# A vision tower on eight cores: variance and first tokens move off VectorE, and the causal mask is added on the diagonal blocks alone

## The chip, the cores and the metric

The kernel runs on one Trainium2 chip, on all 8 cores at once, each with 16 of the 128 images. There is one launch, the cores exchange nothing, and the time is the device time of the slowest core in microseconds. A core has TensorE (PE, with its weight loads as PEld), VectorE (DVE), ScalarE (ACT), GpSimd (POOL) and the queue that issues its transfers (SP).

## The reference, cut to what matters

```python
reduce_feats = x.mean((3, 5))...            # tokenizer: mean of each 4x4 patch
q  = _ln(reduce_feats, ln_q_w, ln_q_b) @ Wq.T
kv = _ln(unf, ln_kv_w, ln_kv_b) @ Wkv.T     # unf: all 16 pixels of a patch
attn = softmax(einsum('bhpd,bhpnd->bhpn', q * scale, k))
h = reduce_feats + einsum('bhpn,bhpnd->bhpd', attn, v) @ proj_w.T + proj_b
h = h + linear_attention(layernorm(h))
# causal attention, 256 tokens, 4 heads of 16
scores = einsum('bhtd,bhsd->bhts', q, k) / sqrt(16)
scores = where(tril, scores, -1e30); att = softmax(scores)
# then a mixture of 8 experts, the two best of each token
```

The layer norm of every pixel needs a mean and a variance over 64 channels. The causal attention of 256 tokens per image is worked in blocks of 128 by 128 tokens: in a row of scores the block on the diagonal needs the triangle of -1e30, the block left of it needs nothing.

## The kernel before, in words

There are four stages, each a set of five engine programs written out by hand: the tokenizer `a`, the linear attention `b`, the causal attention `c` and the experts `d`. Two lists of letters (`first_schedule`, `second_schedule`) say in which order the slices of the stages stand in every engine's stream. Engines go through their streams in order and meet at semaphores alone. Between `a` (with the first half of `b`) and the rest there is one barrier.

The tokenizer takes the 16 images in 8 pairs (`t`), a pair filling the 128 partitions with 2x64 channels. Step `t` has 8 slots `p` of 512 pixels. In slot `p` PE makes the keys of chunk `p` of pair `t` into one of two banks (L554) and the values of a chunk of pair `t-1` or `t-2` into another of two (L558); DVE multiplies keys by queries (L650 `a_prod`), values by weights (L658 `a_vw`) and sums the latter over a patch (L666 `a_ag`). The two banks for keys mean that PE can be one chunk ahead of DVE.

In the same slots the rest of the pair is handed round. For pair `t+1` the 16 pixels of a patch are summed by POOL (L244 to L261, the sums lie in `SUM`), PE forms their mean (L482), DVE subtracts it (L635 `a_cen`, slot 2), ACT squares (L348 `a_csq`), PE averages (L482, slot 3, the mean of squares of the query norm), ACT takes logarithm and exponential (L355, L369), POOL multiplies (L267 `a_xn`), ACT scales (L383), PE projects (slot 7) and ACT copies to `a_q` (L389). For the pixels PE forms means (slot 4) and means of squares (slot 6, L510) into banks `pMU` and `pEX`; ACT squares the mean (L395 `MSQ`) and DVE subtracts it (L642, slot 7, `pixel_var`) into `VAR`; ACT clips it at zero (L401, `variance_guard`), and takes logarithm and exponential in slots 3 and 4 of the next step. For pair `t-1` there are logits (PE L537, slot 1), DVE's scaling and maximum (slot 2), POOL's shift (L273), ACT's exponential (L415), DVE's sum and reciprocal (slot 3), and POOL's weights (L281, L288), which PE spreads over channels (L576, even slots) into banks `pB0` and `pEX`, and ACT copies (L407 `a_wbc`). Bank `pEX` serves both the spread weights and the means of squares, so the spread of slot 0 waits for the variance to be out of it.

For pair `t-3`, slot 0: PE projects the attended values into the upper half of bank `pM`, and DVE adds bias and patch sums into `h1` (L672, `h1_sum`), the first tokens. PE's mean of slot 1 waits for that.

The causal attention takes the images in 4 groups of 4. A group has 12 units `n`: units 0 to 3 (a head each) score the first 128 tokens of the four images against themselves, units 4 to 11 score the second 128 tokens of two images against all 256. A unit is one bank of 512 columns: PE multiplies an identity by the mask table in bf16 (L1523), which starts the sum, and adds the scores in fp32 (L1530 in units 0 to 3, L1535 in the others). DVE takes the maximum, ACT the exponential with its sum, DVE the reciprocal, POOL the division, PE transposes, DVE or ACT copies, PE multiplies by the values. In the mask table of units 4 to 11 two blocks of four are zeros.

## Time and profile before

| what | value |
|---|---|
| median of 3 runs | 555.57 us (553.34 to 556.95) |
| profiled execution | 552.23 us |
| its span, slowest core (core 1) | 550.4 us |
| spans of all cores | 547.8 to 550.4 us |
| mean granted TensorE clock | 0.941 to 0.952 |
| PE busy | 469.1 us, 85% |
| DVE busy | 381.7 us, 69% |
| ACT busy | 291.7 us, 53% |
| POOL busy | 275.6 us, 50% |

The tokenizer runs from the start to about 210 us, the linear attention follows to about 260 us, the causal attention to about 400 us and the experts to the end. In the rows, each line of a timeline is one instruction or a run of equal ones, with its start, its duration, the engine, the line of the kernel, what it writes and reads, and in brackets the idle time of its engine ahead of it and who ended it. Instructions of one engine overlap by some 0.08 us at their ends, so what one takes of its engine is the distance of two starts. An fp32 matmul has two records.

### The profile page before, as it was taken

To read this page: it belongs to the slowest core of one execution; us is meant where nothing else is said; L and a number is where in the kernel's file an instruction comes from. 1 tells how busy PE (TensorE), PEld (TensorE's weight loads), DVE (VectorE), ACT (ScalarE), POOL (GpSimd) and SP (SyncE) were. 2 spreads that over 40 slices of the span, in tenths; PEclk is the share of its full clock that TensorE was granted. 3 is DMA by queue.
4 is the path that set the end of the run, shared out by engine and by line. 5 is a ranking of instruction groups with operands and counts; after the bars stand their busy time and mean duration, and the time that the engine had idled before them with its cause. 6 is when DMAs were issued, how large, how long until landed. Compare 5 with 4: busy or idle time off the path is not lost. (4 is left out here: it accounts for less than half of the span.)

```text
span 550.4 us, 11268 instructions; the slowest of 8 cores (547.8 to 550.4 us)
## 1 busy us (share of the span) xinstructions
PE 469.1 (85%) x4076; PEld 278.6 (51%) x4076; DVE 381.7 (69%) x728; ACT 291.7 (53%) x690; POOL 275.6 (50%) x255
## 2 busy tenths in 40 slices
PE   1789999999998785847697999999578799999997
PEld 1344555555453343744666778777433344444443
DVE  2555899999999685788678695987565655445453
ACT  3456665766733443653457677586663434344342
POOL 0047687568311421785345365655573644566551
PEclk9999999999999796776899999999988989999999
DMA  8980041240000001101021011029201425767600
GB/s 215 346 294 2 2 154 60 98 154 1 2 2 1 2 1 36 58 1 39 10 81 29 2 39 39 21 48 212 59 0 30 97 63 123 158 139 146 127 20 20
DMA packets 17943, 40.39 MB, mean 73 GB/s; under 512 B 6880, under 2 KB 7136, under 8 KB 16864
## 3 DMA queue, kind: packets, MB, share of 16 engines
q1 hardware_dynamic: 17888, 39.67, 27.8%
q8 instruction: 33, 0.54, 0.4%
q14 instruction: 22, 0.18, 0.1%
HBM read 34.29 MB, written 1.18 MB: 64 GB/s over the span
## 5 line engine op out<-in xcount | busy, mean ns | idle before, releaser
L2165 PE MATMUL bank<-h,d_wsb 64*128 64x512 f32 x176 | 89.3, 635 | 10.3 <-DVE d_hidden L2223 7.4
L2120 ACT ACTIVATE d_silu<-bank 128x512 f32<-128x512 f32 x88 | 52.4, 597 | 78.4 <-PE bank L2166 73.8
L1322 POOL TENSOR_TENSOR c_pr<-c_pr,c_rsum 128x512 f32<-128x512 f32 x48 | 50.3, 1049 | 58.6 <-DVE c_rsum L1762 58.3
L1434 ACT ACTIVATE c_pr<-bank,c_mx 128x128 f32<-128x128 f32 (+1 forms) x128 | 52.6, 431 | 41.0 <-DVE c_mx L1755 40.8
L2166 PE MATMUL bank<-d_gate_slots,d_wsb 64*128 64x512 f32 x128 | 66.0, 636 | 0.0
L2223 DVE TENSOR_TENSOR d_more_hidden<-d_silu,bank 128x512 f32<-128x512 f32 x56 | 38.4, 686 | 37.4 <-ACT d_silu L2120 37.3
L407 ACT ACTIVATE a_wbc<-bank 128x512 f32<-128x512 f32 x64 | 34.7, 594 | 40.7 <-PE bank L576 40.7
L650 DVE TENSOR_TENSOR a_prod<-bank,a_q 128x512 f32<-128x512 f32 x64 | 43.7, 684 | 13.9 <-PE bank L554 13.3
L2165 PEld LDWEIGHTS bank<-h,d_wsb 64*128 64x128 f32 x176 | 30.0, 191 | 45.0 <-issue 17.8
L2098 POOL TENSOR_TENSOR d_gate_slots<-h,d_gate_slots 128x512 f32<-128x512 f32 x32 | 41.3, 1302 | 11.1 <-DMA d_gate_slots<-gate_lines 11.1
L1755 DVE TENSOR_REDUCE c_mx<-bank 128x2 f32<-128x512 f32 (+1 forms) x48 | 32.5, 681 | 20.2 <-PE bank L1535 14.2
L658 DVE TENSOR_TENSOR a_vw<-bank,a_wbc 128x512 f32<-128x512 f32 x64 | 43.2, 675 | 3.6 <-PE bank L558 2.7
L2089 POOL TENSOR_TENSOR d_more_hidden<-d_more_hidden,d_gate_slots 128x512 f32<-128x512 f32 x18 | 22.7, 1273 | 42.9 <-DVE d_more_hidden L2223 42.8
L666 DVE TENSOR_REDUCE a_ag<-a_vw 128x32 f32<-128x512 f32 x64 | 43.1, 675 | 0.0
L576 PE MATMUL bank<-a_wt,a_csb 64*64 64x512 f32 x256 | 42.4, 600 | 0.0
L2223 DVE TENSOR_TENSOR d_hidden<-d_silu,bank 128x512 f32<-128x512 f32 x32 | 21.9, 686 | 29.0 <-ACT d_silu L2120 29.0
L1549 PE MATMUL bank<-c_csb,c_pr 128*128 128x128 f32 x192 | 29.9, 278 | 9.8 <-ACT c_pts L1442 4.6
L558 PE MATMUL bank<-a_x,a_w_value 64*64 64x256 f32 x256 | 33.6, 390 | 1.4 <-DVE a_vw L658 1.4
L554 PE MATMUL bank<-a_x,a_w_key 64*64 64x256 f32 x256 | 32.1, 379 | 2.7 <-DVE a_vw L658 2.7
L273 POOL TENSOR_TENSOR a_ls<-a_lg,a_mx 128x512 f32<-128x512 f32 x8 | 8.5, 1058 | 48.7 <-DVE a_mx L682 48.7
L1535 PE MATMUL bank<-c_kr,c_qh 128*128 128x256 f32 x128 | 32.8, 379 | 0.0
L558 PE MATMUL bank<-a_early,a_w_value 64*64 64x256 f32 x256 | 32.6, 382 | 0.0
(240 smaller groups left out, 1160.5 us busy)
## 6 DMA issues: line engine op xcount, KB each, us to landing
a_x<-in_x SPq DMA_DIRECT2D x4, 2048.0 KB, 13.6
d_gate_slots<-gate_lines SPq DMA_DIRECT2D x16, 512.0 KB, 8.7
a_early<-in_x SPq DMA_DIRECT2D x3, 2048.0 KB, 28.1
d_gate_slots<-gate_lines SPq DMA_DIRECT2D x16, 252.0 KB
a_early<-in_x SPq DMA_DIRECT2D x4, 512.0 KB, 10.2
c_qh<-c_qc SPq DMA_DIRECT2D x16, 128.0 KB, 2.3
h<-c_ft SPq DMA_DIRECT2D x16, 128.0 KB, 2.4
d_gate_slots<-gate_lines SPq DMA_DIRECT2D x8, 168.0 KB
```

The costliest lines, as they stand in the source:

```text
L558: last_v = nc.tensor.matmul(pV[j % 2][out_rows, o], w_value[rows, out_rows], patch_row(X[tv % BUFFERS][rows], 2 * g + r), start=True, stop ...
L576: last = nc.tensor.matmul(dst[out_rows, :], csb[rows, a:a + 64], WT[t % 2][rows, :], start=True, stop=True)
L650: nc.vector.tensor_tensor(by_patch(products_of(CHUNKS * t + p)), by_patch(pK[p % 2][:]), over_pixels(Q[t % 2][:, 32 * p:32 * p + 32]), ALU ...
L658: nc.vector.tensor_tensor(VW[j % 2][:], pV[j % 2][:], WBC[j % 4][:], ALU.mult).then_inc(S["vw_ready"], 1)
L666: nc.vector.tensor_reduce(AG[t % 2][:, 32 * g:32 * g + 32], by_patch(VW[j % 2][:]), AX.X, ALU.add).then_inc(S["ag_ready"], 1)
L1322: nc.gpsimd.tensor_tensor(p, p, each(RSUM[n % 4][:, 0:segments], 512 // segments), ALU.mult).then_inc(S["probs_ready"], 1)
L1434: last = nc.scalar.activation(PR[n % 4][:, o], pS[n % 3][:, o], ACT.Exp, bias=MX[n % 3][:, b:b + 1], accum_out=SUM[n % 4][:, b:b + 1])
L2098: nc.gpsimd.tensor_tensor(gates, F2[u][:], gates, ALU.mult).then_inc(S["xg_ready"], 1)
L2120: nc.scalar.activation(SG[k][:], pH1[own(t, n)][:], ACT.Silu).then_inc(S["silu_ready"], 1)
L2165: nc.tensor.matmul(pH1[own(t, n)][:], wsb[gate_rows, cols], F2[u][gate_rows, :], start=True, stop=True)
L2166: last = nc.tensor.matmul(third(t, n)[:], wsb[up_rows, cols], gated[up_rows, :], start=True, stop=True)
L2223: nc.vector.tensor_tensor(HG[(UNITS * t + n) % RING][:], SG[g % 2][:], third(t, n)[:], ALU.mult).then_inc(S["hh_ready"], 1)
```

## The change

The subtraction of the variance moves to POOL, and since POOL does not read a bank, ACT first copies the means of squares out of `pEX` into `VAR` (`copy_squares`, ahead of `q_copy` in slot 7); POOL subtracts in slot 1 of the next step, and ACT's clip moves from slot 7 to slot 2 of the next step. The first tokens are made by ACT (bank plus bias into `h1`, slot 0) and POOL (adds the patch sums, slot 1). DVE loses both. PE's waits on `var_ready` become waits on `var_copied`, and its wait on `h1_ready` one on `h1_copied`.

In the causal attention's units 4 to 11 the mask matmul writes the two diagonal blocks alone (256 columns in place of 512), and the two score matmuls of 256 columns each become four of 128.

```diff
+        def variance(t):
+            pool.wait_ge(S["var_copied"], t + 1)
+            pool.wait_ge(S["msq_ready"], t + 1)
+            nc.gpsimd.tensor_tensor(VAR[:], VAR[:], MSQ[:], ALU.subtract).then_inc(S["var_ready"], 1)
+        def h1_sum(t):
+            pool.wait_ge(S["h1_copied"], t + 1)
+            rows = h1[:, NPATCH * t:NPATCH * (t + 1)]
+            nc.gpsimd.tensor_tensor(rows, rows, SUM[t % 5][:], ALU.add).then_inc(S["h1_ready"], 1)
...
+                if p == 1:
+                    if has(t):
+                        variance(t)
+                    if has(t - 3):
+                        h1_sum(t - 3)
...
+        def copy_squares(t):
+            act.wait_ge(S["stats_ready"], t + 1)
+            wait(act, "sdp_ready", t)
+            nc.scalar.activation(VAR[:], pEX[:], ACT.Copy).then_inc(S["var_copied"], 1)
+        def h1_copy(t):
+            act.wait_ge(S["pj_mm"], t + 1)
+            nc.scalar.activation(h1[:, NPATCH * t:NPATCH * (t + 1)], pM[:, 256:512], ACT.Identity,
+                                 bias=proj_bias16[:]).then_inc(S["h1_copied"], 1)
...
-            wait(pe, "h1_ready", t - 3)
+            wait(pe, "h1_copied", t - 3)
...
-            wait(pe, "var_ready", t)
+            wait(pe, "var_copied", t)
...
-                wait(pe, "var_ready", min(t + 3, PAIRS))
+                wait(pe, "var_copied", min(t + 3, PAIRS))
...
-            nc.vector.tensor_tensor(VAR[:], pEX[:], MSQ[:], ALU.subtract).then_inc(S["var_ready"], 1)
...
-            nc.vector.scalar_tensor_tensor(h1[:, NPATCH * t:NPATCH * (t + 1)], pM[:, 256:512], proj_bias16[:], SUM[t % 5][:],
-                                           ALU.add, ALU.add).then_inc(S["h1_ready"], 1)
...
-            nc.tensor.matmul(pS[n % 3][:], ident_b[:], mask_b[:, min(part, 1), :], start=True, stop=False)
+            if part == 0:
+                nc.tensor.matmul(pS[n % 3][:], ident_b[:], mask_b[:, 0, :], start=True, stop=False)
+            else:
+                nc.tensor.matmul(diagonal(pS[n % 3][:]), ident_b[:], diagonal(mask_b[:, 1, :]), start=True, stop=False)
...
-                    last = nc.tensor.matmul(pS[n % 3][:, 256 * i:256 * i + 256], q[:, i, o + 128:o + 256], k[i][:, o:o + 256],
-                                            start=False, stop=(i == 1))
+                    for kb in range(2):
+                        m = 256 * i + 128 * kb
+                        last = nc.tensor.matmul(pS[n % 3][:, m:m + 128], q[:, i, o + 128:o + 256], k[i][:, o + 128 * kb:o + 128 * kb + 128],
+                                                start=False, stop=(i == 1 and kb == 1))
```

The order on ACT through one step of the tokenizer, from the weights of slot 6 on, stood so before (`a_wbc` are the copied weights, `a_xa` and `a_q` the query's affine and copy, `a_sdp` the clip, `a_early` squares of pixels, `a_csq` to `a_lnv` squares and logarithms):

```order
L407 ACTIVATE a_wbc<-bank 128x512 x2
L383 ACTIVATE a_xa<-a_xn,a_wsb,a_lnq_w 128x256
L389 ACTIVATE a_q<-bank 128x256
L401 ACTIVATE a_sdp<-a_var 128x512
L407 ACTIVATE a_wbc<-bank 128x512 x2
L343 ACTIVATE a_early<-a_early 128x1024 x3
L407 ACTIVATE a_wbc<-bank 128x512 x2
L348 ACTIVATE a_csq<-a_cen 128x256
L415 ACTIVATE a_ex<-a_ls 128x512
L355 ACTIVATE a_lnq<-bank,a_eps 128x256
L362 ACTIVATE a_lnv<-a_sdp,a_eps 128x512
```

and with the change, on the same engine and in the same place, so:

```order
L437 ACTIVATE a_wbc<-bank 128x512 x2
L401 ACTIVATE a_xa<-a_xn,a_wsb,a_lnq_w 128x256
L419 ACTIVATE a_var<-bank 128x512
L407 ACTIVATE a_q<-bank 128x256
L437 ACTIVATE a_wbc<-bank 128x512 x2
L424 ACTIVATE h<-bank,a_proj_bias 128x256
L361 ACTIVATE a_early<-a_early 128x1024 x3
L437 ACTIVATE a_wbc<-bank 128x512 x2
L366 ACTIVATE a_csq<-a_cen 128x256
L445 ACTIVATE a_ex<-a_ls 128x512
L431 ACTIVATE a_sdp<-a_var 128x512
L373 ACTIVATE a_lnq<-bank,a_eps 128x256
```

Two instructions are new (`a_var<-bank` and `h<-bank`), and the clip `a_sdp` has moved from behind `a_q` to ahead of the query's logarithm.

On POOL, one step of the tokenizer from the patch sums on was before:

```order
L258 TENSOR_TENSOR a_pool<-a_pool 128x512
L261 TENSOR_TENSOR a_sum<-a_pool 128x256
L273 TENSOR_TENSOR a_ls<-a_lg,a_mx 128x512
L281 TENSOR_TENSOR a_er<-a_ex,a_rstd 128x512
L288 TENSOR_TENSOR a_wt<-a_er,a_rz 128x512
L267 TENSOR_TENSOR a_xn<-a_cen,a_rsq 128x256
```

and is now, on that engine from the same place:

```order
L258 TENSOR_TENSOR a_pool<-a_pool 128x512
L261 TENSOR_TENSOR a_sum<-a_pool 128x256
L267 TENSOR_TENSOR a_var<-a_var,a_msq 128x512
L273 TENSOR_TENSOR h<-h,a_sum 128x256
L285 TENSOR_TENSOR a_ls<-a_lg,a_mx 128x512
L293 TENSOR_TENSOR a_er<-a_ex,a_rstd 128x512
L300 TENSOR_TENSOR a_wt<-a_er,a_rz 128x512
L279 TENSOR_TENSOR a_xn<-a_cen,a_rsq 128x256
```

The two new ones stand between the patch sums and the shift of the logits.

## Rows read from the trace of the kernel before

**Rows 1.** Busy us by stretch: PE, PEld, DVE, ACT, POOL; granted clock, transfers' share, GB/s.
```profile
80.00:100.00 20.00, 18.64 (x272) 10.47 (x268) 18.64 (x33) 13.32 (x23) 13.84 (x14) 1.00 0.34 122
...
180.00:200.00 20.00, 14.98 (x108) 7.89 (x109) 14.14 (x32) 10.22 (x19) 6.46 (x8) 0.83 0.00 1
...
240.00:260.00 20.00, 12.90 (x54) 8.80 (x56) 16.30 (x32) 6.46 (x19) 13.40 (x14) 0.58 0.12 27
...
320.00:340.00 20.00, 19.65 (x174) 15.84 (x170) 14.91 (x33) 16.25 (x61) 12.68 (x13) 1.00 0.24 54
```
**Rows 2.** Timeline of DVE in steps 2 and 3 of the tokenizer.
```profile
58.84 0.69 DVE L650 TENSOR_TENSOR a_prod<-bank,a_q 128x512 f32<-128x512 f32 x1 [0.74 <-PE bank L554]
...
65.58 0.69 DVE L650 TENSOR_TENSOR a_prod<-bank,a_q 128x512 f32<-128x512 f32 x1
...
76.50 0.69 DVE L642 TENSOR_TENSOR a_var<-bank,a_msq 128x512 f32<-128x512 f32 x1 [0.45 <-PE bank L510]
77.94 0.69 DVE L650 TENSOR_TENSOR a_prod<-bank,a_q 128x512 f32<-128x512 f32 x1 [0.74 <-PE bank L554]
...
81.52 0.47 DVE L672 SCALAR_TENSOR_TENSOR h<-bank,a_proj_bias,a_sum 128x256 f32<-128x256 f32 x1
81.92 0.68 DVE L650 TENSOR_TENSOR a_prod<-bank,a_q 128x512 f32<-128x512 f32 x1
...
85.02 0.68 DVE L650 TENSOR_TENSOR a_prod<-bank,a_q 128x512 f32<-128x512 f32 x1
...
97.37 0.69 DVE L650 TENSOR_TENSOR a_prod<-bank,a_q 128x512 f32<-128x512 f32 x1 [0.74 <-PE bank L554]
```
**Rows 3.** Timeline of PE in the tokenizer, its start and steps 2 to 4.
```profile
30.21 0.65 PE L482 MATMUL bank<-a_sum,a_csb 64*64 64x256 f32 x4 [0.83 <-DVE a_sum L700]
...
64.50 0.38 PE L554 MATMUL bank<-a_x,a_w_key 64*64 64x256 f32 x2
...
83.71 0.38 PE L554 MATMUL bank<-a_early,a_w_key 64*64 64x256 f32 x2
...
86.53 0.43 PE L482 MATMUL bank<-a_csq,a_csb 64*64 64x256 f32 x2 [0.93 <-ACT a_csq L348]
...
93.94 1.93 PE L510 MATMUL bank<-a_early,a_csb 128*32 128x256 f32 x32 [0.43 <-ACT a_wbc L407]
```
**Rows 4.** Timeline of ACT in step 3 of the tokenizer.
```profile
89.17 0.42 ACT L369 ACTIVATE a_rsq<-a_lnq 128x256 f32<-128x256 f32 x1
...
92.72 1.09 ACT L407 ACTIVATE a_wbc<-bank 128x512 f32<-128x512 f32 x2 [1.17 <-PE bank L576]
```
**Rows 5.** Timeline of POOL in step 3 of the tokenizer.
```profile
85.18 1.06 POOL L273 TENSOR_TENSOR a_ls<-a_lg,a_mx 128x512 f32<-128x512 f32 x1 [4.43 <-DVE a_mx L682]
87.08 1.28 POOL L281 TENSOR_TENSOR a_er<-a_ex,a_rstd 128x512 f32<-128x512 f32 x1 [0.84 <-ACT a_ex L415]
...
89.95 0.75 POOL L267 TENSOR_TENSOR a_xn<-a_cen,a_rsq 128x256 f32<-128x256 f32 x1
```
**Rows 6.** Timeline of DVE at the start and the end of the tokenizer.
```profile
27.21 0.69 DVE L642 TENSOR_TENSOR a_var<-bank,a_msq 128x512 f32<-128x512 f32 x1 [1.50 <-PE bank L510]
27.82 2.33 DVE L700 TENSOR_REDUCE a_sum<-a_x 128x64 f32<-128x1024 f32 x2
...
210.42 0.48 DVE L672 SCALAR_TENSOR_TENSOR h<-bank,a_proj_bias,a_sum 128x256 f32<-128x256 f32 x1 [1.22 <-PE bank L482]
```
**Rows 7.** Timeline of ACT at the end of the tokenizer.
```profile
211.05 0.84 ACT L966 ACTIVATE b_qkv<-bank,b_rstd 128x256 f32<-128x256 f32 x2 [5.37 <-DVE b_rstd L1147]
```
**Rows 8.** Chain that ended last, in the causal attention's fourth group: start, us, what.
```profile
368.62 0.89 PE bank L1530 x8
...
369.94 0.21 PE bank L1523
370.16 0.86 PE bank L1535 x4
```
**Rows 9.** Timeline of DVE in the causal attention's second group.
```profile
311.53 0.69 DVE L1755 TENSOR_REDUCE c_mx<-bank 128x2 f32<-128x512 f32 x1 [2.43 <-PE bank L1535]
```

More of the change, by code:

```diff
@@ L99 @@
            "var_ready sdp_ready rstd_ready logit_ready max_ready shift_ready exp_ready z_ready rz_ready "
-           "wt_ready h1_ready").split()
+           "wt_ready h1_ready h1_copied var_copied").split()
 VALUE_ORDER = [0, 4, 1, 5, 2, 6, 3, 7]
@@ L318, in gpsimd @@
             yield from step(t)
+        h1_sum(PAIRS - 1)
     def scalar(act, prepare_next):
@@ L426, in scalar @@
         q_copy(0)
-        variance_guard(0)
+        copy_squares(0)
         def step(t):
@@ L434, in step @@
                     copy_weights(tv, j + 1)
+                if p == 0 and has(t - 3):
+                    h1_copy(t - 3)
                 if p == 0 and has(t + 1):
@@ L443, in step @@
                     exponent(t - 1)
+                if p == 2 and has(t):
+                    variance_guard(t)
                 if p == 3:
@@ L459, in step @@
                 if p == 7 and has(t + 1):
+                    copy_squares(t + 1)
                     q_copy(t + 1)
-                    variance_guard(t + 1)
                 yield
@@ L466, in scalar @@
             yield from step(t)
+        h1_copy(PAIRS - 1)
     def tensor(pe, prepare_next):
@@ L635, in q_centre @@
             nc.vector.tensor_tensor(CEN[:], SUM[t % 5][:], pM[:, 0:256], ALU.subtract).then_inc(S["cen_ready"], 1)
-        def pixel_var(t):
-            dve.wait_ge(S["stats_ready"], t + 1)
-            dve.wait_ge(S["msq_ready"], t + 1)
-            wait(dve, "sdp_ready", t)
-            nc.vector.tensor_tensor(VAR[:], pEX[:], MSQ[:], ALU.subtract).then_inc(S["var_ready"], 1)
         def products(t, p):
@@ L667, in value_sums @@
                                     ALU.add).then_inc(S["ag_ready"], 1)
-        def h1_sum(t):
-            dve.wait_ge(S["pj_mm"], t + 1)
-            nc.vector.scalar_tensor_tensor(h1[:, NPATCH * t:NPATCH * (t + 1)], pM[:, 256:512], proj_bias16[:], SUM[t % 5][:],
-                                           ALU.add, ALU.add).then_inc(S["h1_ready"], 1)
         def scaled_logits(t):
@@ L710, in vector @@
         next(prepare, None)
-        pixel_var(0)
         first_sums(1, 2)
@@ L719, in step @@
                     scaled_logits(t - 1)
-                if p == 7 and has(t + 1):
-                    pixel_var(t + 1)
                 if has(t):
@@ L732, in step @@
                     value_sums(before, last)
-                if p == 0 and has(t - 3):
-                    h1_sum(t - 3)
                 yield
@@ L739, in vector @@
             yield from step(t)
-        h1_sum(PAIRS - 1)
     return Stage(sync, gpsimd, scalar, tensor, vector, signals=S)
@@ L1509, in tensor, with diagonal @@
         pe.wait_ge(S["consts_loaded"], 64)
+        def diagonal(ap):
+            return ap.rearrange("p (i k c) -> p i k c", i=2, k=2)[:, :, 1, :]
         def scores(t, u, n):
```

## The prediction

> **What bounds the kernel now.** I read the busy time by stretch first, since the change touches two stages. In the tokenizer's steady part PE and DVE are both busy 18.64 of 20 us at the full clock; in the middle of the causal attention PE is busy 19.65 of 20 and DVE 14.91 [rows 1]. So the next question is who waits for whom in one step of the tokenizer. There a step is 97.37 - 77.94 = 19.43 us, from the product of slot 7 to the next one [rows 2]. DVE stands still twice in it, 0.45 us ahead of the variance and 0.74 us ahead of the product behind it, both times for PE; PE stands still twice as well, 0.93 us ahead of the query's mean of squares in slot 3, for what DVE started with `a_cen`, and 0.43 us ahead of the means of squares in slot 6, for ACT's copy of the weights [rows 3]. Put together it is a loop: DVE without a pause from the product of slot 7 to `a_cen` of slot 2 (some 8 us), ACT's square, then PE without a pause but the 0.43 us to the keys of slot 7 (some 11 us), and DVE again. The reader is to see that a piece of DVE work is worth its time in the first part and nothing in the second, where DVE waits anyway.
>
> **The variance.** It lies in the second part. Its 0.69 us ends a wait and is followed by a wait [rows 2]; without it the product of slot 7 waits for the same keys, some 1.9 us (77.94 less the 76.05 at which DVE is free) in place of 0.74. I take 0 for a steady step. The bank `pEX` is now freed by ACT: it copies 512 columns in 0.54 us (a pair takes 1.09 [rows 4]) against DVE's 0.69, and has nothing to do in that place, so the spread of slot 0 starts no later. The first variance is another matter. DVE waited 1.50 us for it at 27.21 and then, behind it, did the last two patch sums of pair 1 [rows 6], for which PE waited 0.83 us [rows 3]. With the variance gone these sums, 2.33 us for the two [rows 6], start at about 25.7 and end by 28.1, ahead of the point (29.38) from which PE stood. The wait of **0.83 us** goes whole; the transfers are ahead of it and the following steps start from PE.
>
> **The first tokens.** They lie in the first part, at slot 0, and take 81.92 - 81.52 = 0.40 us of DVE [rows 2]. A step without them shows what comes next. From product 7 to product 2 it is 65.58 - 58.84 = 6.74 us without and 85.02 - 77.94 = 7.08 us with them [rows 2]; but in the step without, the product of slot 2 already starts as the keys of slot 2 arrive, and these keys start 64.50 - 58.84 = 5.66 us behind product 7 there and 83.71 - 77.94 = 5.77 us with the projection on PE [rows 3]. So 7.08 becomes 6.74 + 0.11 = 6.85, a gain of 0.23 us; PE is late next. Steps 3 to 6 have it and an `a_cen` behind it: 4 x 0.23 = **0.92 us**. In step 7 and in step 8 DVE runs through without `a_cen` and PE waits for it: 0.40 each, **0.80 us**. In step 9 PE and ACT set the pace: 0. At the very end DVE waited 1.22 us for the projection, made the last tokens at 210.42 and only then the reciprocal for which ACT had waited 5.37 us until 211.05 [rows 6, 7]. Now ACT itself waits for that projection, copies for 0.4 us from 210.4 and goes on at about 210.75: **0.30 us**.
>
> **What it puts on ACT and POOL.** ACT gets the clip ahead of the query's logarithm, 0.5 us where it had 0.23 us of waiting, so all behind it comes 0.3 us later: `a_rsq` ends at 89.9 where it ended at 89.6 [rows 4], and POOL's `a_xn` starts at 89.95, held by POOL's own weights until then [rows 5]. The delay has then the 1.17 us ahead of 92.72 to vanish in [rows 4]. That is cover, and narrow: if `a_xn` were late, POOL's sums behind it would be too, but they have over 1 us before PE wants them. The token copy (0.4 us, slot 0) delays the squares of pixels, which have a wait of over 1 us behind them. POOL gets a plain two-input subtraction, 1.28 us like `a_er`, and 256 columns, 0.75 us like `a_xn`: 2.03 us into 4.43 us of idle ahead of the shift [rows 5]. I take 0 for both. The Trainium skill speaks against this move: its page GPSIMD Engine Reference, section Engine selection, sends elementwise work on a tile to VectorE and calls GpSimd about twice as slow on two inputs. The rows agree on the rate (1.28 against 0.69, 0.75 against 0.47), and by that rule alone the move would cost 8 x (0.59 + 0.28) = 7.0 us, an estimate; by the idle ahead of the shift it costs nothing.
>
> **The masks.** Of the 48 units 32 change. Such a unit costs PE 0.21 + 0.86 = 1.07 us now, mask and four records of 256 columns; eight records of 128 columns, the form of units 0 to 3, take 0.89 [rows 8]. Half the mask is 0.105. The new unit is 0.105 + 0.89 = 0.995, which saves 0.075 us, or 2.4 us in 32. No row shows a bf16 mask of 256 columns. If it took its 0.21 still, a unit would be 0.03 slower (1.0 us in 32); if the scores stayed at 0.86, it would save 0.105 (3.4 us). I take 0.075, since both halves are nearest to rows. Is it on the path? In the first units of a group DVE waits for PE (2.43 us at 311.53 [rows 9]), and from there to the end of the group DVE runs with no such wait, with PE beside it; in the fourth group the chain leaves PE for DVE and ACT. So about half of it counts: 16 x 0.075 = **1.2 us**.
>
> **The sum.** 0.83 + 0.92 + 0.80 + 0.30 + 1.2 = 4.05 us off the profiled execution's 552.23, which gives 548.2 in its terms. That execution lies 3.3 us under the median of the runs, 555.57; against the median I forecast **551.5 us**. The linear attention and the experts behind have no clock of their own (their transfers are issued when data are there), so I let the gain through.
>
> **Rivals.**
> *Absorbed.* The steady gain is 0.23 us a step because PE is as late as DVE, and in the causal attention DVE and PE share the path. If both are eaten, the first 0.83 and some 0.2 stay: 554.5. For it: PE's 18.64 of 20 us [rows 1]. Against: PE's 0.93 us wait is for DVE's part [rows 3]. 0.17.
> *DVE is the pace.* If every microsecond off DVE counted, seven variances at 0.60 and six tokens at 0.40 give 6.6 us, with 0.83 and all 2.4 of the masks 9.8: 545.8. Against: DVE waits 1.19 us a step [rows 2]. 0.15.
> *Weight loads laid bare (slower).* The four pieces need their weights twice, eight loads a unit in place of four. Were they not hidden behind 128 columns, each would stand on PE's path in 32 units. It would have to add (2.85 + 5.6) / 32 = 0.26 us a unit over today's to make the kernel 1% slower: 561. Against: eight records with eight loads take 0.89 us in units 0 to 3 [rows 8]. 0.05.
> *The clock.* The granted clock is 0.83 at 180 to 200 us and 0.58 at 240 to 260, between PE's two levels of 1.2 and 2.4 GHz, where PE was busy 14.98 and 12.90 of 20 us, and 1.00 where it was busy 18.64 [rows 1]. Small shifts can move where it falls. 12.90 us of PE at 0.58 would be 9.0 at 0.83; with half of that on the path the stage moves 2 us either way: 549.5 or 553.5. The Trainium skill, page TensorE: Matmul & The Clock Gate, section What's actually happening, has PE's clock halved after a time of little matmul work; by that rule, less PE work in the causal attention works against the gain, but 19.65 of 20 us busy leaves it far from that. 0.08, both signs.
> That the change does not do what it says is ruled out: DVE's stream has lost all 16 instructions.
>
> **How the numbers follow.** The forecast (549.5 to 553.5) has 0.55. The range takes in most of the case of DVE's pace and the absorbed case, and the runs' own scatter: 546.0 to 555.5. A measurement of this kernel tells 1% from no change. Faster than 550.0: 0.15 of DVE's pace, 0.11 of the forecast's own lower end, 0.04 of the clock: 0.30. Slower by over 1%: 0.06. The rest, 0.64, is within 1%.
>
> **What would show it.** In the profile after: steps of 19.2 us in place of 19.43 from step 3; DVE's wait ahead of the product of slot 7 at 1.9 us, and PE's wait in slot 3 at 0.7; no wait of PE for the second patch sums; POOL's wait ahead of the shift near 2.4; the mask record about half as long in units 4 to 11, with 1.00 us from mask to transposes. I am wrong if the step falls to 18.5 (DVE was the pace), if it stays at 19.4, if mask to transposes grows over 1.07, or if the stage from 180 to 260 us changes its length by more than 2 us.

## The result and the profile after

| | before | after |
|---|---|---|
| median of 15 runs each | 554.05 us | 551.92 us |
| profiled execution | 552.23 us | 551.48 us |
| its span, slowest core | 550.4 us | 549.3 us |
| its spans, all cores | 547.8 to 550.4 us | 541.1 to 549.3 us |

The ratio is 0.9952, with a 95% interval of 0.9932 to 0.9971: 2.65 us less (1.6 to 3.8) where the prediction had 4.05. The forecast of 551.5 us holds and so does "within 1%"; the working behind it holds in part. Executions in which one die ran at a lower clock are left out of all ratios.

The first part of the page after (busy time, share of the span, instructions):

```profile
PE 470.7 (86%) x4204; PEld 286.7 (52%) x4204; DVE 374.9 (68%) x712; ACT 298.8 (54%) x706; POOL 291.1 (53%) x271
```

DVE lost 6.8 us of work and 16 instructions, PE gained 128 (four more records in each of 32 units). The shortest and the longest core after, with the mean clock:

```profile
core 3: 541.1 us, clock 0.955
...
core 7: 549.3 us, clock 0.941
```

Here is the first surprise: the cores lie 8.2 us apart where they lay 2.6 apart (over all executions that count, 6.9 on average where it was 4.6). Over these the mean core fell from 549.8 to 546.1 us, 3.7 us, but the slowest of the eight, which is the time, from 552.0 to 549.6 only.

**The steady step.** The timeline of DVE on core 7, the two products of slot 7 around step 2, to be laid beside [rows 2]:

```profile
57.04 0.69 DVE L678 TENSOR_TENSOR a_prod<-bank,a_q 128x512 f32<-128x512 f32 x1 [2.54 <-PE bank L589]
...
76.14 0.69 DVE L678 TENSOR_TENSOR a_prod<-bank,a_q 128x512 f32<-128x512 f32 x1 [1.88 <-PE bank L589]
```

And on core 1, around step 4:

```profile
94.33 0.69 DVE L678 TENSOR_TENSOR a_prod<-bank,a_q 128x512 f32<-128x512 f32 x1 [1.88 <-PE bank L589]
...
113.49 0.69 DVE L678 TENSOR_TENSOR a_prod<-bank,a_q 128x512 f32<-128x512 f32 x1 [1.88 <-PE bank L589]
```

DVE waits 1.88 us in one piece ahead of product 7 (1.9 was forecast). The steps 3 to 6, from product 7 to product 7, are 19.16 us on all cores, 19.43 before (the one exception is told below); step 2, which makes no first tokens, has its 19.10 in both; step 7 fell from 16.95 to 16.56. PE's waits on core 7, steps 3 and 4 [rows 3]:

```profile
80.73 1.06 PE L572 MATMUL bank<-a_prod,a_csb 128*32 128x512 f32 x5 [0.15 <-issue]
...
85.65 0.43 PE L517 MATMUL bank<-a_csq,a_csb 64*64 64x256 f32 x2 [0.70 <-ACT a_csq L366]
...
93.07 1.93 PE L545 MATMUL bank<-a_early,a_csb 128*32 128x256 f32 x32 [0.43 <-ACT a_wbc L437]
```

0.93 became 0.70, the 0.23 that was forecast, and 0.43 stayed. The first line is a pause that no semaphore ends; step 3 took 20.35 us with it, on this core alone. POOL in step 2 of core 7 [rows 5]: it subtracts in 1.29 us and still waits 2.51 us ahead of the shift, forecast near 2.4.

```profile
60.10 1.29 POOL L267 TENSOR_TENSOR a_var<-a_var,a_msq 128x512 f32<-128x512 f32 x1
63.89 1.06 POOL L285 TENSOR_TENSOR a_ls<-a_lg,a_mx 128x512 f32<-128x512 f32 x1 [2.51 <-DVE a_mx L704]
```

**The start.** PE on core 1, from the query's first product to the mean of squares of pair 1. Before, with the 0.83 us of [rows 3] in it, the piece took 33.46 - 27.01 = 6.45 us:

```profile
27.01 0.65 PE L482 MATMUL bank<-a_xa,a_wsb 64*64 64x256 f32 x4
...
33.46 0.65 PE L482 MATMUL bank<-a_csq,a_csb 64*64 64x256 f32 x4 [0.70 <-ACT a_csq L348]
```

And after:

```profile
25.45 0.65 PE L517 MATMUL bank<-a_xa,a_wsb 64*64 64x256 f32 x4
25.93 1.89 PE L589 MATMUL bank<-a_early,a_w_key 64*64 64x256 f32 x16
27.66 0.60 PE L517 MATMUL bank<-a_sum,a_csb 64*64 64x256 f32 x4
28.09 1.89 PE L589 MATMUL bank<-a_early,a_w_key 64*64 64x256 f32 x16
30.69 0.65 PE L517 MATMUL bank<-a_csq,a_csb 64*64 64x256 f32 x4 [0.71 <-ACT a_csq L366]
```

Now it takes 5.24 us. That is 1.21 us less, more than the wait of 0.83 that went, since matmuls that follow each other without a wait start before the last one's recorded end (1.89 of duration, 1.73 to the next start).

**The end of the tokenizer.** The timeline of PE before, core 1:

```profile
209.25 1.12 PE L482 MATMUL bank<-a_ag,a_proj 64*64 64x256 f32 x4 [2.94 <-DVE a_ag L666]
211.00 2.08 PE L1038 MATMUL bank<-bw_w_all,h 64*128 64x256 f32 x8 [0.63 <-issue]
```

The same place after, core 1:

```profile
203.95 1.12 PE L517 MATMUL bank<-a_ag,a_proj 64*64 64x256 f32 x4 [2.94 <-DVE a_ag L694]
206.49 2.08 PE L1054 MATMUL bank<-bw_w_all,h 64*128 64x256 f32 x8 [1.42 <-issue]
```

What lies between the two, on ACT:

```profile
205.12 0.47 ACT L424 ACTIVATE h<-bank,a_proj_bias 128x256 f32<-128x256 f32 x1 [4.93 <-PE bank L517]
205.49 0.29 ACT L999 ACTIVATE b_sd<-b_v,b_eps 128x8 f32<-128x8 f32 x1
206.05 0.84 ACT L982 ACTIVATE b_qkv<-bank,b_rstd 128x256 f32<-128x256 f32 x2 [0.27 <-DVE b_rstd L1163]
```

And on POOL:

```profile
205.67 0.72 POOL L273 TENSOR_TENSOR h<-h,a_sum 128x256 f32<-128x256 f32 x1 [7.95 <-ACT h L424]
```

The linear attention's first product needs the last tokens. They came through one engine and now come through two, ACT and then POOL: 1.75 us from the projection's start to that product became 2.54. On the other cores the pair is the same at equal clock (1.28 to 2.07 where the projection ran fast). ACT does not go on sooner either: its root `b_sd`, which the 5.37 us of [rows 7] had covered, now stands behind the copy, DVE's reciprocal waits for it, and `b_qkv` starts 2.10 us behind the projection, 1.80 before. I had put down a gain of 0.30 here; it is a loss of 0.79.

**The masks.** The timeline of PE after in a unit of the second group, core 7:

```profile
309.53 0.27 PE L1546 MATMUL bank<-c_mask_b,c_ident_b 128*128 128x256 bf16 x1
309.64 1.06 PE L1560 MATMUL bank<-c_kr,c_qh 128*128 128x128 f32 x8
310.53 0.60 PE L1574 MATMUL bank<-c_csb,c_pr 128*128 128x128 f32 x4
```

0.11 + 0.89 = 1.00 us from mask to transposes, 1.07 before [rows 8], as forecast. Units 4 to 11 of a group take 15.54 and 18.68 us in the first two groups where they took 16.07 and 19.22, 0.54 less for 7 x 0.075. But then PE waits longer for the group's last copies, timeline of PE on core 7:

```profile
326.37 0.63 PE L1574 MATMUL bank<-c_csb,c_pr 128*128 128x128 f32 x4 [0.71 <-DVE c_pts L1793]
```

The same wait before, on the same core:

```profile
326.61 0.63 PE L1549 MATMUL bank<-c_csb,c_pr 128*128 128x128 f32 x4 [0.26 <-DVE c_pts L1768]
```

From unit 11 to the next group's first unit it is 2.52 and 2.84 us where it was 2.13 and 2.46. So 0.4 of 0.54 comes back in each of these two groups (0.3 in the third). In cores without a low clock in the second group, the causal attention takes 127.12 us after and 127.75 before: 0.6 us net for 32 units, not 1.2.

**The clock.** In the causal attention the mean of the cores did not move at all, 128.72 us before and 128.70 after. PE after, core 7, between units 14 and 16:

```profile
299.98 0.72 PE L1574 MATMUL bank<-c_csb,c_pr 128*128 128x128 f32 x4 [2.35 <-ACT c_pts L1458]
300.48 1.06 PE L1602 MATMUL bank<-c_csb,c_ur 128*128 128x128 f32 x4
301.34 0.63 PE L1544 MATMUL bank<-c_mask_b,c_ident_b 128*128 128x512 bf16 x1
301.76 1.92 PE L1553 MATMUL bank<-c_kr,c_qh 128*128 128x128 f32 x8
```

The eight records of the scores take 1.92 us where they take 1.05 in the unit before: PE is at 1.2 GHz right behind a wait of 2.35 us. Six of the eight cores show this after, three of eight before, and a core with it needs 2.1 us more for the stage. The summary by stretch, columns as in [rows 1], from 296 to 312 us of after, on core 7, which has the low clock:

```profile
296.00:312.00 16.00, 13.65 (x114) 11.63 (x115) 8.41 (x20) 10.11 (x45) 6.62 (x7) 0.89 0.01 2
```

And on core 3, which has not:

```profile
296.00:312.00 16.00, 13.65 (x125) 11.33 (x125) 10.13 (x24) 10.91 (x48) 7.29 (x8) 1.00 0.01 3
```

Equal busy time of PE, 114 matmul records against 125. To see the whole kernel in this way I cut each core's span by its own instructions. The table has, for the profiled execution of each kernel, the mean of eight cores in us: from the start of the span to the last product's start (L678), and from there from start to start: to the last patch sum (L694), the causal attention's first exponential (L1450), its last probabilities copied by DVE (L1793), the last row of the gates (L1915), the last output (L2260); in brackets the part at 1.2 GHz where it matters. Behind the last output there are another 3.2 to 3.3 us on the mean core, but 4.0 in e5 (3.8 to 4.2 by core); why is not shown.

| kernel | product | patch sum | exponential | probabilities | gates | output |
|---|---|---|---|---|---|---|
| before | 171.8 | 35.4 | 58.3 | 128.7 (2.6) | 49.4 (13.2) | 102.1 |
| after | 169.0 | 35.0 | 59.5 | 128.7 (7.3) | 48.4 (8.5) | 101.3 |
| e1 tokenizer alone | 169.4 | 34.6 | 59.4 | 129.9 (5.6) | 49.6 (14.9) | 101.9 |
| e2 masks alone | 172.1 | 35.4 | 58.0 | 128.4 (6.8) | 48.2 (8.1) | 101.2 |
| e5 variance alone | 171.4 | 36.3 | 57.5 | 130.1 (5.3) | 49.7 (14.9) | 102.1 |
| e6 tokens alone | 171.5 | 35.6 | 58.7 | 130.0 (5.6) | 49.7 (15.8) | 102.1 |
| e9 wait filled | 169.0 | 35.0 | 59.4 | 127.8 (4.4) | 50.0 (14.8) | 101.8 |
| e10 tokens, filled | 172.5 | 35.0 | 59.4 | 128.6 (3.5) | 48.2 (7.6) | 101.2 |
| e11 mean later, swap | 162.6 | 35.1 | 59.5 | 129.0 (8.0) | 48.3 (8.5) | 101.3 |
| e12 the same, filled | 162.2 | 35.4 | 59.6 | 128.2 (5.8) | 50.9 (15.6) | 101.6 |

Each row is one execution. The span of the mean core scatters from one execution of a kernel to the next, by 0.5 us (standard deviation) before, 1.1 after and 1.3 in e2. So a difference of 1 us between two rows, in a stretch whose code is the same, says where the time went in these two executions and not what the kernels do on average.

### The profile page after: what moved, and what is told of

The parts are those of the page before. It is cut to its first block and busy times, and to the rows that moved or that the text cites. A ratio compares the mean times of both kernels' runs of the same rounds, so it can differ in the third digit from the quotient of the medians.

```text
span 549.3 us, 11547 instructions; the slowest of 8 cores (541.1 to 549.3 us)
## 1 busy us (share of the span) xinstructions
PE 470.7 (86%) x4204; PEld 286.7 (52%) x4204; DVE 374.9 (68%) x712; ACT 298.8 (54%) x706; POOL 291.1 (53%) x271
## 5 line engine op out<-in xcount | busy, mean ns | idle before, releaser
L1450 ACT ACTIVATE c_pr<-bank,c_mx 128x128 f32<-128x128 f32 (+1 forms) x128 | 52.5, 429 | 41.7 <-DVE c_mx L1780 41.6
L678 DVE TENSOR_TENSOR a_prod<-bank,a_q 128x512 f32<-128x512 f32 x64 | 43.9, 685 | 24.6 <-PE bank L589 23.9
L437 ACT ACTIVATE a_wbc<-bank 128x512 f32<-128x512 f32 x64 | 34.6, 593 | 41.2 <-PE bank L611 41.2
L2190 PEld LDWEIGHTS bank<-h,d_wsb 64*128 64x128 f32 x176 | 29.8, 189 | 45.3 <-issue 17.9
L694 DVE TENSOR_REDUCE a_ag<-a_vw 128x32 f32<-128x512 f32 x64 | 43.1, 675 | 0.0
L2114 POOL TENSOR_TENSOR d_more_hidden<-d_more_hidden,d_gate_slots 128x512 f32<-128x512 f32 x18 | 22.7, 1273 | 34.6 <-DVE d_more_hidden L2248 34.5
L1560 PEld LDWEIGHTS bank<-c_kr,c_qh 128*128 128x128 f32 x256 | 32.0, 196 | 6.1 <-issue 6.0
L1560 PE MATMUL bank<-c_kr,c_qh 128*128 128x128 f32 x256 | 34.7, 280 | 0.0
```

Source lines behind the costliest of these rows:

```text
L678: nc.vector.tensor_tensor(by_patch(products_of(CHUNKS * t + p)), by_patch(pK[p % 2][:]), over_pixels(Q[t % 2][:, 32 * p:32 * p + 32]), ALU ...
L694: nc.vector.tensor_reduce(AG[t % 2][:, 32 * g:32 * g + 32], by_patch(VW[j % 2][:]), AX.X, ALU.add).then_inc(S["ag_ready"], 1)
L1450: last = nc.scalar.activation(PR[n % 4][:, o], pS[n % 3][:, o], ACT.Exp, bias=MX[n % 3][:, b:b + 1], accum_out=SUM[n % 4][:, b:b + 1])
L1560: last = nc.tensor.matmul(pS[n % 3][:, m:m + 128], q[:, i, o + 128:o + 256], k[i][:, o + 128 * kb:o + 128 * kb + 128], start=False, stop=( ...
L2190: nc.tensor.matmul(pH1[own(t, n)][:], wsb[gate_rows, cols], F2[u][gate_rows, :], start=True, stop=True)
```

## The experiments

The theory: the tokenizer and the units gain as by the sum, and the clock, whose low stretches lie elsewhere once the work comes a few us earlier, takes part of it back and sets the cores apart. Rivals: the parts hinder each other; DVE is the real pace; the loss is somewhere else.

**Each half alone.** e1 keeps the old masks and scores, e2 the old tokenizer.

> The tokenizer's half of the change alone (variance and first tokens off DVE), with the old masks: full 512-column mask and two score matmuls of 256 columns. My theory: nearly the whole gain is this half. Step 19.16 us from product 7 to product 7 in place of 19.43, step 7 shorter by 0.4, the last patch sum 2.9 to 3.3 us earlier in the median of the cores; time 0.5% under the kernel before (ratio 0.993 to 0.997). Rival, that the masks made the gain: ratio 0.999 to 1.001. A third: the causal attention's second group is in its longer form (14.2 us from its first mask to that of unit 4, in place of 12.5) on most cores with the change; if the new timing of the tokenizer brings that, it shows here too, if fewer matmul columns bring it, at most 3 of 8 cores have it here.

Measured: 0.9988 (0.9971 to 1.0005). The steps are 19.16 and step 7 is 16.56 on all eight cores, so the tokenizer's gain is whole without the masks; the ratio missed. In code that e1 shares with before, the causal attention was slower: 129.9 us for 128.7. The long second group is on seven of the eight cores, not on three at most: the masks do not bring it.

> The masks' half alone: diagonal blocks, four score matmuls of 128 columns in units 4 to 11; the tokenizer as before. My theory, read from the trace with both: units 4 to 11 of a group take 0.54 us less (16.07 and 19.22 become 15.54 and 18.68), and 0.3 to 0.4 us of it comes back in the wait between unit 11 and the next group, since DVE sets that stretch; 0.5 to 0.7 us are left of the four groups, ratio 0.998 to 1.000. The prediction on record had 1.2 us (0.998); all 2.4 us would be 0.9957. Rival, the clock: the second group takes its longer form (14.2 us) on 5 or more of 8 cores because PE does less, and the ratio is 1.000 to 1.003.

Measured: 0.9991 (0.9971 to 1.0011), and the units as forecast. The mean core fell 2.8 us (549.8 to 547.0), far more than 0.6; in the profiled execution five cores take 46.4 to 46.9 us in the stretch to the gates in place of 49.6, and the slowest core needs 53.3 for it. The time shows only that one. The clock as rival was right in part: five of eight cores have the long second group here.

**Each half of the tokenizer alone.** e5 has the old tokens and masks, e6 the old variance and masks.

> Only the variance leaves DVE (ACT's copy out of the bank, POOL's subtraction, ACT's clip two slots into the next step); first tokens on DVE and old masks. Theory: nothing in a steady step (19.43 stays, DVE's wait ahead of product 7 grows from 0.74 to 1.9), 0.8 us once at the start, where PE no longer waits for the second pair's patch sums: ratio 0.998 to 0.999. Rival, DVE is the pace: 0.6 us in each of 7 steps, steps of 18.8, ratio 0.991. Rival, ACT as the new holder of the bank: the step grows over 19.5.

> Only the first tokens leave DVE (ACT's copy with bias, POOL's sum); variance on DVE and old masks. Theory: steps 3 to 6 fall from 19.43 to 19.16, step 7 by 0.4, and the end by 0.3 to 0.7; the wait of 0.8 us for the patch sums at the start stays. Together 1.8 to 2.2 us, ratio 0.996 to 0.997. Rival, the two only work together: 19.43 stays.

Measured: 1.0014 (0.9998 to 1.003) and 1.0028 (1.0013 to 1.0044), where both should be faster. By their own places they do as they should. The start takes 5.24 us in e5 and 6.46 in e6 on every core, so it is the variance's; the steady steps are 19.43 in e5 and 19.21 in e6, so they are the tokens' (the last 0.05 needs both); the 0.79 at the end is in e1 and e6 and not in e2 or e5. But seven of e5's cores take 36.2 to 36.6 us to the last patch sum where six of eight took 35.1 to 35.2, with twice the time at 1.2 GHz (6.8 us for 3.4), and all eight take 130.1 in the causal attention, where five of eight took 127.75 before. Not one instruction differs there. The longer tail behind the last output adds 0.7. In e6 seven cores have one longer step besides, 19.5 to 21.48 us. The timeline of PE on core 5:

```profile
99.67 1.04 PE L556 MATMUL bank<-a_prod,a_csb 128*32 128x512 f32 x3
101.96 1.91 PE L556 MATMUL bank<-a_prod,a_csb 128*32 128x512 f32 x13 [1.24 <-issue]
```

PE stands in the midst of 16 equal matmuls for 1.24 us and waits for nothing that the profile shows. In the list of transfers queue 8, of the kind "instruction", brings blocks of 16 KB some 10 us apart; here one started at 82.0 us, the next only at 99.2 and was there at about 100.4. The queues of core 5 from 99 to 100.6 us (packets, MB, share) have it:

```profile
q8 instruction: 1, 0.02, 5.0%
```

On core 7 of after such a gap (61.1 to 77.7 us) stands ahead of the pause in the step of 20.35. Before has gaps of 15 us on three cores, with a loss of at most 0.14. Over the profiled executions of all fourteen kernels 40 of the 448 steps 3 to 6 are longer by 0.3 us or more, and in or just ahead of every one of them two blocks of queue 8 start 12.5 to 17.2 us apart, in 38 of them more than 14; in others a gap of 14 to 16 us costs nothing. In e5 no two blocks in these steps start over 13 us apart, and none is longer. That PE had run out of instructions is my reading; no kernel here changed the fetch.

**Is it DVE or PE that is late next?** e3 moves the query's mean of squares, some matmuls on PE, from the end of slot 3 behind the spread of weights in slot 4. No DVE instruction moves:

```diff
+                if p == 4 and has(t + 1):
+                    q_var(t + 1)
...
-                if p == 3 and has(t + 1):
-                    q_var(t + 1)
```

> The changed kernel, with one instruction pair moved: the query's mean of squares on PE stands behind the spread of weights of slot 4 in place of the end of slot 3. Theory of the loop (DVE from product 7 to the centring, ACT, then PE to the keys of slot 7): PE's 0.7 us wait for ACT's square is covered by the spread (0.87 us), so the step falls from 19.16 to about 18.5 us, 6 steps make about 4 us, ratio to the kernel before about 0.988. Rival, DVE is the pace: its work in a step is some 17.3 us, it would gain nothing from a matmul that moves, and the step stays within 0.1 of 19.16.

Measured: 0.9904 (0.9885 to 0.9924), where 0.988 was expected. The steps are 18.30 us, 0.86 less, but for one step of 18.7 to 20.3 us on each core, with the gaps of queue 8 again. PE's wait of 0.70 us for ACT's square is gone and its 0.43 is left; DVE lost no work and still the step fell, so DVE was not the pace. As at the start, the gain is more than the wait that went. DVE on core 1 still waits for PE, less than the 1.88 us of after:

```profile
75.99 0.69 DVE L678 TENSOR_TENSOR a_prod<-bank,a_q 128x512 f32<-128x512 f32 x1 [1.22 <-PE bank L589]
```

e7 and e8 put one idle instruction on DVE, a maximum over 256 columns, 0.32 us to the next start, into slot 0 or into slot 7 of steps 1 to 8 of the changed kernel.

```diff
+                if p == 0 and has(t - 1):     # e8: p == 7
+                    filler()
```

> The changed kernel with one more DVE instruction in slot 0 of steps 1 to 8, a maximum over 256 constant columns that nobody reads, some 0.4 us of DVE. In the loop's first part DVE has no pause, but in steps with the projection PE's keys of slot 2 are 0.17 us late to it: theory, the step grows by 0.40 less 0.17, from 19.16 to about 19.4. Rival, PE alone sets the step: 19.16 stays.

> The same extra DVE instruction, but ahead of the product of slot 7, where DVE waits 1.9 us for PE. Theory: the step stays at 19.16 and the wait there shrinks by 0.4. Rival, DVE is the pace wherever it works: 19.56.

Measured, one execution each: steps 3 to 6 of 19.37 us with the filler in slot 0, 19.16 with it in slot 7 (but for one longer step on three cores and on one). That is the loop of the prediction: of 0.32 us ahead of `a_cen` 0.21 is paid, behind it nothing. Product 7 on core 1, in e7 and then in e8, where the wait has shrunk from 1.88 by the 0.33 us of the filler:

```profile
113.42 0.69 DVE L683 TENSOR_TENSOR a_prod<-bank,a_q 128x512 f32<-128x512 f32 x1 [1.81 <-PE bank L590]
112.78 0.69 DVE L683 TENSOR_TENSOR a_prod<-bank,a_q 128x512 f32<-128x512 f32 x1 [1.55 <-PE bank L590]
```

In step 7, where DVE does not wait for PE, the filler costs its 0.32 in either place. The two times, 556.38 and 555.62, were 4 to 5 us over the changed kernel's for 1.4 and 0.3 us of longer steps; the later stretches differ again without a change there.

**Does the mask weigh on the late units at all?** e4 leaves the mask out of units 4 to 11, so its scores of later tokens are not excluded (the unit's first score matmul then starts the sum, which the lines below leave out):

```diff
-            else:
-                nc.tensor.matmul(diagonal(pS[n % 3][:]), ident_b[:], diagonal(mask_b[:, 1, :]), start=True, stop=False)
```

> The changed kernel without any mask matmul in units 4 to 11 (that part of the causal mask is left out): PE has 0.11 us less again in each of 32 units. If DVE sets the second half of a group, units 4 to 11 shrink by up to 0.75 us more and the wait behind them grows by most of it, so the four groups lose under 1 us more. If PE sets it (the prediction's half), 1.7 us; if all of it counts, 3.4 us.

Measured, one execution: 547.71 us, 3.8 less than the changed kernel's profiled execution, more than the 1 us. Of it 0.3 us is in the causal attention (128.37 for 128.70, though it has more low clock, 9.0 us for 7.3) and 1.3 in the stretch behind it, where seven cores take 46.4 to 46.9. Four cores with 8.4 us at 1.2 GHz in the causal attention take 128.4 us where the changed kernel's cores with about as much (8.2 to 9.2) take 129.2. So the units' own worth stays under 1 us; that the time fell by more I put down to the clock.

**The clock by itself.** Behind unit 14 PE waits anyway. e9 gives it 20 matmuls of 256 bf16 columns there, into the half of a bank that is about to be overwritten. e10 does the same to e6.

```diff
+                if n == 2 and t == 1:
+                    for _ in range(20):
+                        nc.tensor.matmul(pYT[:, 256:512], ident_b[:], mask_b[:, 0, 0:256], start=True, stop=True)
```

> The changed kernel with 20 more matmuls (ident_b by 256 columns of the mask, 0.107 us each, so some 2.1 us) in PE's order behind the scores of unit 14, into the half of pYT that the next values overwrite, and nothing else. PE waits there in any case: 2.35 us on core 7 ahead of the transposes at 299.98 us, and right behind that wait 6 of 8 cores of the changed kernel show 3.4 us of the 1.2 GHz level, with units 16 to 20 taking 2 us more than on the other two. Theory (the clock takes back part of the gain, and it falls behind a stretch in which PE did nothing): with the wait filled no core shows the low level between units 14 and 20, causal attention up to the last copy of probabilities takes about 127.1 us on all cores instead of 129.2 on six of them; ratio to the kernel before 0.990 to 0.994, against 0.9952 of the changed kernel. Rival (the low level comes by place or by core, whatever PE does there): causal attention stays at 129.2 on most cores, ratio 0.995 to 0.996. Second rival (the fillers are late themselves and hold up the transposes): all cores 0.3 to 1 us longer there, ratio 0.996 to 0.998.

> The kernel in which only the first tokens are moved to ScalarE and GpSimd (old variance, old masks), which took 1.0028 of the kernel before, with the same 20 filling matmuls ahead of the transposes behind unit 14. Theory (its shorter tokenizer is eaten by the low clock behind that wait, in causal attention 129.8 us against 127.75 on five of eight cores before): 127.7 us on all cores that had 129.8, the time 1.5 to 2 us shorter, ratio 0.998 to 1.000. Rival (the loss of the moved tokens has another place, PE's pauses at 101 us or the clock in the gates and experts): causal attention gets shorter but the ratio stays at 1.001 to 1.003.

e9, PE on core 7:

```profile
295.92 2.35 PE L1706 MATMUL bank<-c_mask_b,c_ident_b 128*128 128x256 bf16 x20
298.44 0.63 PE L1574 MATMUL bank<-c_csb,c_pr 128*128 128x128 f32 x4 [0.17 <-ACT c_pts L1458]
298.90 0.60 PE L1602 MATMUL bank<-c_csb,c_ur 128*128 128x128 f32 x4
299.34 0.38 PE L1544 MATMUL bank<-c_mask_b,c_ident_b 128*128 128x512 bf16 x1
299.55 1.05 PE L1553 MATMUL bank<-c_kr,c_qh 128*128 128x128 f32 x8
```

The wait is 0.17 us, the scores take 1.05, and no core shows a low clock between units 14 and 20 any more: the fill decided the clock right behind it. The Trainium skill says it in the page TensorE: Matmul & The Clock Gate, section What's actually happening: the slow state is the default and activity releases it; the trace agrees, 0.89 of clock without and 1.00 with the filling, from 296 to 312 us on core 7. The time did not follow: 0.9951 (0.9922 to 0.9979), as without, where 0.990 to 0.994 was expected. In the profiled execution the stretch to the gates, 48.4 us, is now 50.0, from 46.4 to 53.3 by core. The summary by stretch, 394 to 444 us of e9, on core 7:

```profile
394.00:444.00 50.00, 40.46 (x176) 17.04 (x170) 28.89 (x50) 20.91 (x32) 26.00 (x20) 0.77 0.17 35
```

And on core 6:

```profile
394.00:444.00 50.00, 40.47 (x216) 17.87 (x214) 33.04 (x59) 23.23 (x37) 30.09 (x24) 0.97 0.26 58
```

PE is busy 40.5 us in both and does 176 matmuls in one, 216 in the other. Core 7 needs 53.3 us to the gates, core 6 46.4. Over the five executions of e9 the mean core fell by 4.8 us against the kernel before on the same chip (550.2 to 545.4), the changed kernel's by 3.7; with a scatter of 1 us neither a gain by the fill nor a longer stretch as the rule is shown. In e10 that stretch fell to 48.2, from 49.7, and the ratio from 1.0028 to 0.9963 (0.9946 to 0.9981). That is 3.6 us of the ratios, clear of noise; the times themselves, 555.08 and 552.93 us, were taken on two chips, each beside the kernel before. I had expected 1.5 to 2, since only part of it, 1.3 us, lies in the causal attention, where the fill is. One fill, two results in the time: where PE has its 1.2 GHz later on is not set by the fill alone.

**The better kernel.** e11 adds to e3 that ACT copies the second bank of weights first, for which PE waited 0.43 us (PE then waits for one copy in place of two, DVE for both). What its expectation calls the query variance on DVE is e3's move on PE:

```diff
-                    copy_weights(tv, j)
-                    copy_weights(tv, j + 1)
+                    for k in ((j + 1, j) if j == 0 else (j, j + 1)):
+                        copy_weights(tv, k)
```

> The changed kernel with the query variance one slot later on DVE (as in e3_query_mean_later, ratio 0.9904, steps 18.30 us) and, new, ACT copying the second bank of the weights' broadcast before the first in slot 6, so that PE's wait of 0.43 us for that copy goes. If that wait is on the path that sets the step: steps 18.30 to about 17.9 us, 5 steps, 2 us less, ratio 0.987. If DVE's own 18.2 us of work sets the step now: steps stay at 18.2 to 18.3 and the ratio at 0.990 to 0.991.

Measured: 0.9863 (0.9843 to 0.9884), 546.08 us. The steps are 17.82 us (one step of 17.9 to 19.1 on six cores), and PE has no wait left in them. DVE on core 1 waits 0.72 us for PE once a step:

```profile
90.44 0.69 DVE L678 TENSOR_TENSOR a_prod<-bank,a_q 128x512 f32<-128x512 f32 x1 [0.72 <-PE bank L589]
```

DVE waits and PE does not: this is PE's own pace. It is the fastest kernel of the study. With the wait behind unit 14 filled as well:

> The kernel of e11_query_mean_swap (ratio 0.9863; causal attention 129.2 us on seven of eight cores, low clock 8 to 9 us in it) with the 20 filling matmuls behind unit 14 of e9. In e9 they cleared the low level from causal attention on all cores (mean 127.77 us against 128.70) but the stretch from the last copied probabilities to the last rows of the gates grew from 48.4 to 50.0 us, so that the time did not move; in e10 both stretches got shorter and the ratio fell by 0.0065. If what follows is set only by whether the wait is filled: as in e9, causal attention 127.8, next stretch 50.0, ratio 0.985 to 0.988. If it goes by where the later stretches come to lie in time: causal attention 127.8 as well, the next stretch anywhere between 46.4 and 50.7 us, ratio between 0.980 and 0.988.

Measured: 0.988 (0.9816 to 0.9944), from three executions between 544.43 and 549.71 us. The causal attention is shorter, 128.2 for 129.0, the stretch behind longer, 50.9 for 48.3. The first of the two expectations is nearer, but three executions 5 us apart do not settle it.

## Why the prediction held, and where it did not

| term | forecast | measured |
|---|---|---|
| first variance off DVE | 0.83 | 1.21 |
| steps 3 to 6 | 0.92 | 4 x 0.27 = 1.08 |
| step 7 | 0.40 | 0.39 |
| step 8, to the last patch sum | 0.40 | 35.14 - 34.87 = 0.27 |
| the end, last tokens | 0.30 | -0.79 |
| masks, 32 units | 1.2 | 0.6 |
| sum | 4.05 | 2.76 |

*The time.* The forecast of 551.5 us lies 0.4 from the measured 551.92 partly by luck. It was counted down from 555.57, the median of three executions; the median of fifteen is 554.05, and 4.05 us under that would be 550.0. A gain put 1.4 us too high and a start 1.5 us too high cancel.

*The loop* was right: which part of DVE's work counts (e7, e8), what a step gains, that the steady variance is worth nothing (e5: 19.43), PE's 0.70 and DVE's 1.88. That ACT and POOL take the moved work for nothing in the steps held too. The page GPSIMD Engine Reference of the Trainium skill, section Engine selection, that spoke against the move was right about the rate, 1.29 us for 0.69 in the steps, and its price falls due where nothing covers it: in the 0.72 us of POOL at the end.

*The step that failed outright* is "ACT itself waits for that projection, copies for 0.4 us and goes on": it followed ACT alone and forgot that PE needs the tokens, which now pass two engines, and that ACT's root stands behind the copy, so that ACT goes on 0.30 us later and not sooner. I wrote that the end gains 0.30 us; it loses 0.79.

*The masks* were sized right by the unit (1.00 us) and too high for the path. I let half of the units count. DVE sets the end of each group, so 0.3 to 0.4 of 0.54 us comes back there in three of the four, and a quarter of the 2.4 us is left.

*The clock* was a rival with 0.08, sized at 2 us in one stage. It fell in other stages. In the profiled executions the mean core got 1.9 us back behind the causal attention (48.4 for 49.4, 101.3 for 102.1) and lost what the masks had won inside it (7.3 us at 1.2 GHz for 2.6). From the last product to the first exponential, which holds the stage from 180 to 260 us, it takes 94.5 us for 93.7: under the 2 us named as a sign of being wrong, and the 0.79 of the end is in it. And the cores lie further apart: the slowest one lies 3.5 us over the mean core where it lay 2.2 over it. So the mean core's 3.7 us is near the sum of 4.05 partly by chance, and 2.4 of it reach the slowest core. That it is the clock that sets the cores apart is argued from cores like 7 and 3 above; no kernel here holds it still. *Absorbed* and *DVE is the pace* fall with the steps of 19.16, *Weight loads laid bare* with the unit of 1.00.

Open is why the low stretches come to lie where they do. The parts alone are 0.9988 and 0.9991, together 0.9952. On the mean core they add up, 1.5 and 2.8 us, together 3.7; in the time of the slowest core they do not. Tokens alone are slower, with a filled wait faster. In the table the way from the last patch sum to the last output takes 335.8 to 340.9 us on the mean core, and changed code accounts for at most 1.4 of that; the rest goes with the low stretches, and no rule by which it could be forecast came out.

## What to carry to other kernels

Draw the loop of one step first, and price a moved instruction by the part of the loop it stood in: here 0.40 us ahead of one subtraction was worth 0.27 a step, 0.69 behind it nothing, and e3's and e11's reordering, without work taken away, gave more than the whole change. Then follow every value that now passes two engines to its last use, where nothing covers the second. Where one engine's clock moves with its own pauses, judge a change of a few us by its own stretches on every core, for the slowest core lay 2.0 us over the mean core in e5 and 4.4 in e2.

## What the runs showed of the hardware

- A filled wait changes the clock right behind it: 2.35 us of nothing on PE, then eight fp32 records in 1.92 us; with 20 idle matmuls in the wait (e9), 1.05 us.
- Eight fp32 records of 128 columns with their eight weight loads take 0.89 us, four of 256 columns with four loads 0.86: twice as many loads of 128x128 cost 0.03 us.
- PE stood for 1.24 us amid equal matmuls at a gap of 17 us between two blocks of queue 8 (instruction); a step of 19.21 us was 21.48 with it. Seven of e6's eight cores had a longer step, six of them the same one. In all kernels each longer step has such a gap, not each gap a longer step; that the gap is the cause was not tested.
